# Where the gates are turned and the output bias is made in a fused four-layer block: end of the expert loop, or within its second and third step

### What is the reference?

```python
# layer 1; combine holds the two chosen gates of each token
h = gelu_new(jnp.einsum('nc,ech->neh', xf, w_fc) + b_fc)
out = jnp.einsum('neh,ehc->nec', h, w_proj) + b_proj
y = jnp.einsum('nec,ne->nc', out, combine)
# layer 3; onehot holds the one chosen expert of each token
h1 = jnp.maximum(jnp.einsum('th,ehf->etf', xt, W1) + b1[:, None, :], 0.0)
ye = jnp.einsum('etf,efh->eth', h1, W2) + b2[:, None, :]
y = jnp.einsum('te,eth->th', onehot, ye) * gate[:, None]
# around both
x = x + jnp.tanh(g_ffn[l]) * y
```

### Which lines change?

For layers 1 and 3 alone: the two transposes of the gates now stand ahead of the second expert's down product and write the second half of ybank; VectorE, not ScalarE, copies them to gate_t, ahead of its add of the second expert; the two bias products stand ahead of the third expert's down product, in the second half of ybank too, and VectorE adds them to acc ahead of its add of the third expert. The last step of the slot holds none of this any more. The first up product no longer waits for the copy, and a phase's first down product waits for the last add of the phase before instead of for its expert_sum.

```diff
--- before.py
+++ after.py
@@ -724,8 +724,6 @@
                                 pe.wait_ge(hid_ready, 2 * (done - 1))
                             else:
                                 pe.wait_ge(hid_ready, 2 * done if e == 0 else 2 * (done - 1) + u + 1)
-                        if e == 0 and n and (n - 1) // LANES in (1, 3):
-                            pe.wait_ge(gate_t_ready, biased(n))
                         if layer == 2:
                             last = mm(hbank[:, done % 2, u * S:(u + 1) * S], (glu_w1, glu_w3)[u][:, e, :], fn.normed_t[:, :],
                                       start=True, stop=True)
@@ -737,14 +735,30 @@
                                 last = mm(o, up_lo[:, e, cols], normed_hi[:, :], start=False, stop=True)
                         last.then_inc(up_psum, 1)
 
+                def turn_gates(n):
+                    pe.wait_ge(gate_ready, n + 1)
+                    for t in range(TT):
+                        last = nc.tensor.transpose(ybank[:, S + t * P:S + (t + 1) * P], gate_pad[:, t, :], ident[:, :])
+                    last.then_inc(gate_turned, 1)
+
+                def output_bias(n):
+                    layer = n // LANES
+                    pe.wait_ge(gate_t_ready, biased(n) + 1)
+                    for t in range(TT):
+                        last = mm(ybank[:, S + t * D:S + (t + 1) * D], gate_t[:, t * P:(t + 1) * P], out_bias[layer][:, :],
+                                  start=True, stop=True)
+                    last.then_inc(bias_psum, 1)
+
                 def down(n, e):
                     layer, done = n // LANES, experts_before(n) + e
                     pe.wait_ge(w_down[layer], 32 if layer == 2 else 16)
                     pe.wait_ge(hid_ready, 2 * (done + 1))
-                    if e:
+                    if done:
                         pe.wait_ge(y_acc, done)
-                    elif n:
-                        pe.wait_ge(x_new[(n - 1) % LANES], 2 * ((n - 1) // LANES) + 2)
+                    if layer in (1, 3) and e == 1:
+                        turn_gates(n)
+                    if layer in (1, 3) and e == 2:
+                        output_bias(n)
                     for t in range(TT):
                         o = ybank[:, t * D:(t + 1) * D]
                         if layer == 2:
@@ -754,22 +768,6 @@
                                 last = mm(o, hidden[:, done % 2, c, t * P:(t + 1) * P], down_w[layer][:, e, c, :],
                                           start=(c == 0), stop=(c == CH - 1))
                     last.then_inc(y_psum, 1)
-
-                def turn_gates(n):
-                    pe.wait_ge(gate_ready, n + 1)
-                    pe.wait_ge(hid_ready, 2 * experts_before(n + 1))
-                    for t in range(TT):
-                        last = nc.tensor.transpose(hbank[:, 0, t * P:(t + 1) * P], gate_pad[:, t, :], ident[:, :])
-                    last.then_inc(gate_turned, 1)
-
-                def output_bias(n):
-                    layer = n // LANES
-                    pe.wait_ge(gate_t_ready, biased(n) + 1)
-                    pe.wait_ge(y_acc, experts_before(n + 1))
-                    for t in range(TT):
-                        last = mm(ybank[:, t * D:(t + 1) * D], gate_t[:, t * P:(t + 1) * P], out_bias[layer][:, :],
-                                  start=True, stop=True)
-                    last.then_inc(bias_psum, 1)
 
                 def sum_step(slot, s):
 
@@ -827,8 +825,6 @@
                             if f is not None:
                                 pe.wait_ge(hid_ready, 2 * experts_before(prev))
                             turn(fn, prev, hbank[:, 1, :])
-                        if s == EXPERTS + 1 and layer in (1, 3):
-                            turn_gates(f)
                         if prev is not None and s == 2:
                             turn_heads(prev)
                         if prev is not None and s == 3:
@@ -849,8 +845,6 @@
                             logits(prev)
                         if nxt is not None and s == STEPS + 1:
                             spread_q(nxt)
-                        if s == EXPERTS + 1 and layer in (1, 3):
-                            output_bias(f)
                         if a is not None and s == STEPS + 1:
                             times_v(a, 2)
 
@@ -947,10 +941,6 @@
                             act.wait_ge(hid_ready, 2 * (done - 1))
                             act.activation(pre_act[:, done % 2, 0, :], hbank[:, done % 2, 0:S], ACT.Tanh, scale=0.5)\
                                .then_inc(glu_tanh, 1)
-
-                def copy_gates(n):
-                    act.wait_ge(gate_turned, biased(n) + 1)
-                    act.activation(gate_t, hbank[:, 0, 0:S], ACT.Copy).then_inc(gate_t_ready, 1)
 
                 act.wait_ge(const_made, 1)
                 act.activation(exp_sum[:, :], minus_half[:, :], ACT.Exp).then_inc(table_read, 1)
@@ -988,8 +978,6 @@
                         if prev is not None and s == STEPS + 1:
                             copy_turned_high(prev)
                             copy_turned(fn, prev, hbank[:, 1, :])
-                        if f is not None and s == EXPERTS + 1 and f // LANES in (1, 3):
-                            copy_gates(f)
                         if a is not None and 2 <= s and not glu and not gelu_first:
                             exponentials(a, s - 2)
                         if (slot, s) in splits:
@@ -1234,6 +1222,17 @@
                     dve.tensor_tensor(hidden[:, done % 2, 0, :], hbank[:, done % 2, S:2 * S], gelu_t[:, done % 2, 0, :], ALU.mult)\
                        .then_inc(hid_ready, 1)
 
+                def copy_gates(n):
+                    dve.wait_ge(gate_turned, biased(n) + 1)
+                    dve.tensor_copy(gate_t, ybank[:, S:2 * S]).then_inc(gate_t_ready, 1)
+
+                def add_output_bias(n):
+                    k = biased(n) + 1
+                    dve.wait_ge(bias_psum, k)
+                    dve.tensor_tensor(acc[:, :, :].rearrange("p t n -> p (t n)"), ybank[:, S:2 * S],
+                                      acc[:, :, :].rearrange("p t n -> p (t n)"), ALU.add).then_inc(bias_added, 1)
+                    dve.wait_ge(bias_added, k)
+
                 def add_expert(n, e):
                     layer, done = n // LANES, experts_before(n) + e
                     dve.wait_ge(y_psum, done + 1)
@@ -1241,6 +1240,10 @@
                         dve.wait_ge(gate_ready, n + 1)
                     else:
                         dve.wait_ge(y_acc, done)
+                    if layer in (1, 3) and e == 1:
+                        copy_gates(n)
+                    if layer in (1, 3) and e == 2:
+                        add_output_bias(n)
                     for t in range(TT):
                         o, y = acc[:, t, :], ybank[:, t * D:(t + 1) * D]
                         g = 0.5 if e == EXPERTS else gate_use[:, t, e:e + 1]
@@ -1249,14 +1252,6 @@
                         else:
                             last = dve.scalar_tensor_tensor(out=o, in0=y, scalar=g, in1=o, op0=ALU.mult, op1=ALU.add)
                     last.then_inc(y_acc, 1)
-
-                def add_output_bias(n):
-                    k = biased(n) + 1
-                    dve.wait_ge(bias_psum, k)
-                    dve.wait_ge(y_acc, experts_before(n + 1))
-                    dve.tensor_tensor(acc[:, :, :].rearrange("p t n -> p (t n)"), ybank[:, 0:S],
-                                      acc[:, :, :].rearrange("p t n -> p (t n)"), ALU.add).then_inc(bias_added, 1)
-                    dve.wait_ge(bias_added, k)
 
                 def expert_sum(n):
                     layer, b = n // LANES, n % LANES
@@ -1342,8 +1337,6 @@
                         if a is not None and s == STEPS:
                             heads_out(a, 0)
                         if f is not None and s == EXPERTS + 1:
-                            if fl in (1, 3):
-                                add_output_bias(f)
                             expert_sum(f)
                         if s == 4 and nxt is not None:
                             statistics(an, nxt, 0)
```

### Where does the old version spend its time?

The page is one execution under the profiler, slowest core; times in us unless marked ns, Lnnn a source line. Parts: engine busy times, 40 slices in busy tenths (PEclk is TensorE's granted clock), DMA queues, the critical chain, the costliest instruction groups (busy, mean ns, idle before and its releaser), DMA issues.

```text
span 794.5 us, 17744 instructions
## 1 busy us (share of the span) xinstructions
PE 738.6 (93%) x6288; PEld 606.0 (76%) x6320; DVE 521.3 (66%) x2338; ACT 398.3 (50%) x739; POOL 104.1 (13%) x166
## 2 busy tenths in 40 slices
PE   4888999999999999999999998898999999999997
PEld 3454877878878788787888886666666788897987
DVE  6687666666577665755556559898989865654232
ACT  1444445454445667677676753433342454555443
POOL 6496132020000000000010100000000001000000
PEclk9778999999999999999999999999999999999999
DMA  5626401000001140000000001100000000000000
GB/s 158 194 67 167 109 28 54 2 2 1 2 2 41 54 120 2 2 1 1 1 2 1 2 2 41 40 1 2 1 2 1 1 2 1 8 2 9 1 8 7
DMA packets 22294, 22.70 MB, mean 29 GB/s; under 512 B 3248, under 2 KB 16064, under 8 KB 22208
## 3 DMA queue, kind: packets, MB, share of 16 engines
q1 hardware_dynamic: 22208, 21.57, 9.8%
HBM read 21.04 MB, written 0.52 MB: 27 GB/s over the span
## 4 chain that ended last, share of the span: by engine, by line
PE 81%; DVE 10%; issue 4%; ACT 3%; SPq 0%; DMA 0%; ACTq 0%; DVEq 0%
PE ybank L550 25%; PE hbank L550 22%; PE smax L550 13%; PE sexp L550 11%; PE cbank L550 7%; DVE smax L1095 2%; PE cbank L685 2%; DVE qm_stack L1115 1%; DVE acc L1250 1%; ACT probs L905 1%; DVE q_lo L1036 1%; DVE up_lo L1121 1%; DVE row_max L1095 1%; DVE gelu_t L1230 1%; PE smax L569 0%
## 5 line engine op out<-in xcount | busy, mean ns | idle before, releaser
L905 ACT ACTIVATE probs<-sexp 128x1024 f32<-128x1024 f32 x96 | 98.4, 1025 | 118.4 <-PE sexp L550 118.0
L943 ACT ACTIVATE hidden<-hbank,hid_bias 128x256 f32<-128x256 f32 x256 | 100.5, 475 | 75.4 <-PE hbank L550 75.2
L550 PE MATMUL ybank<-down_a,hidden 128*128 128x128 f32 x1024 | 129.4, 279 | 1.6 <-DVE acc L1250 1.6
L550 PEld LDWEIGHTS ybank<-down_a,hidden 128*128 128x128 f32 x1024 | 119.3, 192 | 8.1 <-issue 2.3
L1095 DVE CUSTOM_DVE_ANT_0 smax<-smax,mask 128x256 f32<-128x256 f32 x224 | 88.2, 455 | 53.1 <-PE smax L550 47.9
L550 PE MATMUL hbank<-normed_hi,up_hi 128*128 128x256 f32 x384 | 116.3, 303 | 1.4 <-ACT hidden L943 1.3
L550 PE MATMUL hbank<-normed_lo,up_hi 128*128 128x256 f32 x384 | 107.8, 281 | 0.0
L550 PE MATMUL hbank<-normed_hi,up_lo 128*128 128x256 f32 x384 | 107.7, 281 | 0.0
L1250 DVE SCALAR_TENSOR_TENSOR acc<-ybank,gate_use,acc 128x128 f32<-128x128 f32 x224 | 67.9, 345 | 50.6 <-PE ybank L550 50.2
L550 PEld LDWEIGHTS hbank<-normed_hi,up_hi 128*128 128x128 f32 x384 | 72.4, 189 | 9.3 <-issue 6.6
L550 PE MATMUL smax<-k_stack,q_stack 32*128 32x256 f32 x480 | 61.3, 329 | 18.6 <-DVE qm_stack L1115 14.0
(11 more groups left out here) (204 smaller groups left out, 1289.8 us busy)
## 6 DMA issues: line engine op xcount, KB each, us to landing
up_in<-in_up_w SPq DMA_DIRECT2D x24, 256.0 KB, 2.6
pre_act<-in_mask SPq DMA_DIRECT2D x16, 256.0 KB, 2.9
glu_w<-in_glu_w SPq DMA_DIRECT2D x3, 512.0 KB, 5.6
x<-in_x SPq DMA_DIRECT2D x4, 128.0 KB, 4.1
ctx_t<-in_ctx_t SPq DMA_DIRECT2D x4, 128.0 KB, 4.0
out<-x SPq DMA_DIRECT2D x4, 128.0 KB, 1.8
wk<-in_wk SPq DMA_DIRECT2D x4, 64.0 KB, 2.8
wv<-in_wv SPq DMA_DIRECT2D x4, 64.0 KB, 2.6
```

Source lines behind the costliest of these rows:

```text
L550: return nc.tensor.matmul(o, lhs, rhs, **kw)
L905: last = act.activation(probs[:, k % PROBS, :, :, :].rearrange("p j t n -> p (j t n)"), sexp[:, :, :].rearrange("p j n -> p (j n)"), ACT.Exp)
L943: last = act.activation(hidden[:, done % 2, 2 * u + c, :], hbank[:, u, c * S:(c + 1) * S], func, bias=hid_bias[layer][:, e, 2 * u + c:2 * ...
```

### What were the times without the change?

| | before |
|---|---|
| median of 3 runs | 798.26 us |
| profiled execution | 796.2 us |
| its span in the trace | 794.5 us |
| TensorE busy | 738.6 us (93%) |
| VectorE busy | 521.3 us (66%) |
| ScalarE busy | 398.3 us (50%) |
| chain that ended last, by engine | TensorE 81%, VectorE 10%, issue 4%, ScalarE 3% |

### Faster or slower?

The kernel needs nearly the same time, 0.36% more.

The kernel became slower: 801.68 us (median of 12 runs, 799.74 to 803.54) against 798.98 us for the kernel before in the same rounds (12 runs, 796.89 to 800.33); the ratio is 1.0036, 95% interval 1.0026 to 1.0047. Run again in other rounds it came out at 801.69 us, ratio 1.0043 (1.0025 to 1.0061). The profiled execution took 803.51 us, with a span of 801.8 us.

A forecast was written before the change was run, and what follows sets the result against it. TensorE was taken to bound the kernel; -0.5 us (tail), +0.2 us (slot before) and +0.6 us (other six phases) made about +0.3 us, expected to cancel, giving 798.1 us, range 795.7 to 800.2 us.

The forecast's parts named there:

- The tail gives 1.3 us: Last slot: the uncovered 1.3 us before the sum into x goes, 0.8 us of TensorE work reappears earlier; net -0.5 us.
- In layer 1 ScalarE sets the pace: Layer 1 boundaries: ScalarE's table load turns part of the gain into a wait; +0.1 us a phase, +0.6 us over six phases.
- The boundary into layer 2: One of the six phases expected near even; no term of its own, only the general charge of +0.1 us a phase.
- The two phases of layer 3 with attention beside them: Two of the six phases expected near even, under the same general charge of +0.1 us a phase.
- In the slot before the last: Slot without attention: about 0.6 us comes back at the boundary against 0.8 us put in; +0.2 us.
- VectorE's copy and add leave 0.1 to 0.2 us of slack: Between a down product and the add that frees ybank: both fit, with that slack estimated before the next down product.
- About +0.3 us: Sum of the terms over the whole kernel, which losing ScalarE's copy and the looser waits should cancel.
- The strongest way to the other side: TensorE's gaps swallow the moved work, each boundary gives back 0.6 us: 793 to 795 us; faster by over 0.2%: chance 0.33.

### Why was the prediction wrong?

The prediction was 798.1 us, within 0.2% of before, with a range up to 800.2 us; measured were 801.68 us against 798.98 us (ratio 1.0036). The main cause is layer 1: 0.70 us of TensorE's work was put into each expert loop, and at the boundaries within layer 1 ScalarE, not TensorE, sets when the next phase goes on, so 0.38, 0.36 and 0.49 us of it were not given back, where the prediction had charged 0.1 us each. Priced from the traces at equal clock, the whole move costs 1.1 us, which alone would have left the time just within the range, at 800.1 us. The other 1.6 us of the 2.7 us go mostly with the move in layer 1 as well, but how they arise is not shown (last point below).

A phase is one layer of one of the four sequences: phases 4 to 7 are layer 1, 8 to 11 layer 2, 12 to 15 layer 3. Its length is taken from its first down product to that of the next phase, so it holds its expert loop and the boundary behind it.

- **The tail gives 1.3 us, and 0.8 us reappear in the same slot: -0.5 us.** Right. The sum into x follows the last add after 0.04 us instead of 1.33 us, the second and third down product come 0.21 and 0.49 us later, and the last phase is 0.52 us shorter. With the move made in the last phase alone it was 0.53 us shorter. The moved work is 0.70 us, not the 0.8 us taken for it.
- **In layer 1 ScalarE sets the pace; charged with 0.1 us a phase.** Right mechanism, wrong size: this is the term that failed. At one boundary TensorE reached the first up product 0.45 us sooner relative to ScalarE's table load of 1.28 us; the wait ahead of the second up product grew from 0.29 to 0.73 us and took it back. Phases 4, 5 and 6 lost 0.38, 0.36 and 0.49 us, 1.23 us together, the same in three traces to 0.05 us. With Relu for Gelu in both kernels (no table load at the boundary, 33 loads became 1) the three lost 0.03 us, and the move saved 0.50 us from phase 4 to the end instead of costing 1.68 us. In the times the loss was gone (799.09 us without the move, 796.92 us with it), though the intervals of the two against the kernel before overlap, so that a gain is not shown. The Trainium skill says under "ScalarE: Activation LUTs", Table sets, that cheap functions such as relu are in every table set, and under What ACT_TABLE_LOAD costs it gives about 1283 ns for a load; the traces agree on both, the load being 1.28 us.
- **The boundary into layer 2, charged the same 0.1 us.** It went the other way: phase 7 became 0.71 us shorter. In the kernel before TensorE stood 0.69 us behind VectorE's product into hidden there, and this wait is gone after the change, so the boundary gave back 1.4 us against 0.70 us put in. With the move in layer 1 alone 0.19 and 0.25 us of this were lost again in phases 8 and 9; the prediction had no term for either.
- **The two phases of layer 3 with attention beside them, charged the same 0.1 us each.** They lost nothing (49.40 to 49.39 us and 46.05 to 46.06 us). Their activation has no table load, and at the boundary between the two TensorE waits in neither kernel from the router product on, so it got all of its 0.70 us back. At the boundary behind them it waits for ScalarE in both, 0.93 us before and 1.15 us after, and still nothing was lost; that this boundary too is TensorE's is not shown.
- **In the slot before the last, about 0.6 us comes back at the boundary: +0.2 us.** Wrong: 0.1 us came back, and the phase became 0.59 us longer. There the first up product must wait until VectorE has read the logits out of the same bank. In the kernel before the bias products ran inside that wait and were nearly free:

```profile
761.49 0.69 PE L550 MATMUL ybank<-out_bias,gelu_t 128*128 128x128 f32 x4
761.67 0.17 DVE L1162 TENSOR_TENSOR logit<-hbank,route_bias 128x16 f32<-128x16 f32 x1 [0.17 <-PE hbank L550]
...
762.21 0.36 PE L550 MATMUL hbank<-normed_hi,up_hi 128*128 128x256 f32 x1
```

In the changed kernel TensorE is idle instead:

```profile
768.97 0.61 PE L550 MATMUL hbank<-router,ffn_normed_t 128*128 128x8 f32 x4 [0.75 <-ACT ffn_normed_t L871]
769.62 0.17 DVE L1150 TENSOR_TENSOR logit<-hbank,route_bias 128x16 f32<-128x16 f32 x1 [0.17 <-PE hbank L550]
770.05 0.36 PE L550 MATMUL hbank<-normed_hi,up_hi 128*128 128x256 f32 x1 [0.47 <-DVE logit L1150]
```

- **VectorE's copy and add leave 0.1 to 0.2 us of slack.** Right: no instruction waited for them in eight phases. In the last slot the adds that free ybank end 0.28 and 0.16 us before TensorE's next product into it; in layer 1 more than 1.9 us are left.
- **About +0.3 us, which the loss of ScalarE's copy and the looser waits should cancel.** Not so, though the boundary into layer 2 gave something back. The phases from 4 on came to +1.68 us: layer 1's three boundaries +1.23, the one into layer 2 -0.71, layer 2 with its clock +1.09 (phases 8 to 11), layer 3 +0.07 us.
- **The strongest way to the other side: gaps of TensorE swallow the moved work.** Its sum does not come out: eight times 0.6 us and the tail's 1.3 us off 798.26 us are 792.2 us, not 793 to 795 us. Nor did the gaps swallow anything where it was measured: in the last slot the work cost its full 0.21 and 0.49 us.
- **What the sum left out: the granted clock, and a rest.** With the move in layer 1 alone, at the clock of before over layer 2 (0.97 over 480 to 530 us), the loss from phase 4 on was 1.03 us; the changed kernel ran there at 0.93 in both of its traces and lost 1.68 and 2.49 us. The move in the last phase alone, which up to there is the kernel before, also had 0.93 in its trace, so a lower clock there isn't the mark of the change. Of the measured 2.7 us, 1.1 us is the move itself (1.03 us from layer 1, 0.07 us from layer 3), and 0.6 to 1.4 us more came with the clock in layer 2 in the two traces of the changed kernel. Yet it is not chance alone: of the 35 executions with the move in layer 1 and Gelu none took less than 799.7 us, while 49 of 69 of the kernel before did, and 9 of 10 with the move and Relu. With the move in layer 1 alone the median rose by 2.4 us, with 1.03 us of it in the phases. Whether such a kernel meets the lower clock more often, or starts later, stays open.

### What carries over to other kernels?

Before work is moved out of a boundary, ask for each boundary which engine's chain ends last there: work of TensorE that stands in a wait for another engine is nearly free, and the same work inside a loop that TensorE fills costs its whole length each time. Price each boundary by its own rows, as one kernel can have several kinds: here those within layer 1, with a table load, gave back about two fifths of 0.70 us, those of layer 3 with attention all, the one that waits for a read of a shared bank a sixth, and the one into layer 2 twice as much as was put in. At the tail, where nothing covers the chain, the same move pays. And where the effects sought are a few tenths of a percent, compare stages at equal clock, and the spread of many executions, before a difference of medians is put down to a mechanism.

### What did the runs show of the hardware?

The granted clock moves between its two levels at places that differ from run to run of one program: over the first 80 us its mean was 0.72 in one trace of the changed kernel and 0.79 in the other. In the first of them it stood at 1.00 from 504.0 to 512.6 us, while TensorE was busy for 7.01 of 8.60 us, and at 0.50, the 1.2 GHz level, from 512.6 to 519.4 us, while TensorE was busy for 6.70 of 6.80 us:

```profile
504.00:512.60 8.60, 7.01 (x63) 5.30 (x63) 8.31 (x35) 3.60 (x9) 0.92 (x2) 1.00 0.25 79
512.60:519.40 6.80, 6.70 (x33) 5.61 (x31) 4.36 (x13) 2.62 (x7) 0.00 (x0) 0.50 0.04 15
```

All eight traces of this study have the same instructions up to the first down product of phase 0, and it came between 85.70 and 91.27 us. The mean clock does not put them in order: the former had 0.83 over the first 80 us and the latter 0.72, but two traces with 0.89 came at 90.00 and 90.07 us. What sets the start is thus not shown.

Phase 13, the same length within 0.02 us in the four traces whose clock stayed at 1.00 over 720 to 745 us (46.05 to 46.07 us), took 47.59 to 47.61 us in the four at 0.93: 1.54 us with one short stretch at the low level. Such a difference is larger than the 1.1 us that the move costs. Phase 8 took 39.90 us at 1.00 and 41.89 us at 0.93, with the same code. The Trainium skill says under "TensorE: Matmul & The Clock Gate", Part 1, that the point at which the clock rises differs from run to run; the traces agree.

The table load cost 1.28 us and no more. Its page in the Trainium skill, "ScalarE: Activation LUTs", What ACT_TABLE_LOAD costs, adds a drain of about 1380 ns; here the load began 0.01 us after the activation ahead of it and the hidden units 0.02 us after the load (load 424.88 to 426.16 us, hidden units from 426.18 us), so in this kernel the measurement decides for 1.28 us.
